# A graph-network kernel: one two-input VectorE instruction for compare, weight and count, and gathers issued ten pairs ahead at the end

### Which function is being tuned?

```
h = silu(edge_scalars @ fc_w1 / sqrt(8)); weight = h @ fc_w2 / sqrt(64)
gs, gv = f_s[edge_src], f_v[edge_src]
...
mid = segment_sum(edge_feat, edge_dst, num_segments=N) / sqrt(16)
c_s, c_v = lin2(mid)
angle = 0.1 * (mid_s @ lin3_w) / sqrt(96) * node_attr
out = layernorm(x + cos(angle) * self_connection(x) + sin(angle) * conv)
```

### Which lines change?

Five things change in the edge stage.

1. L610 and L620 become one instruction per tile, a `scalar_tensor_tensor`: (destinations equal own) times weight, written to `same_sb`, with the sum of the row in `later_cnt`. The matrices in `same_sb` are now weighted. The first 128 columns of `weight_sb` are 1 on and above the diagonal, the last 128 are 2^-8. So the matmul of L349 gives sums up to and with the row itself instead of the whole tile's, which for the last row of a destination is the same, and the carried sum comes in times 2^-8.
2. To balance that, `lin2` is scaled by 2^-8 and `is_last` is 0 or 2^8. The powers of two are exact.
3. The bounds of the two comparisons change, since the row now counts itself: above 1 and below 2. `is_last` is made by a `scalar_tensor_tensor` with a small constant tile `back`, where it was a `tensor_scalar`.
4. `same_done` takes the place of `cnt_done`; the tile `junk_sb` and one wait go.
5. `TAIL` goes from 8 to 10.

```diff
--- before.py
+++ after.py
@@ -17,7 +17,8 @@
 X_RING = 48
 GATHER_SEMS = 16
 AHEAD = 60
-TAIL = 8
+TAIL = 10
+HANDED = 2.0 ** -8
 SLOTS = 4
 CHUNK = 4
 ROUNDS = 2
@@ -85,6 +86,7 @@
             column += columns
         ident_sb, weight_sb, fc_w1_sb, fc_w2_sb, lin1_a_sb, lin1_b_sb, lin2_a_sb, lin2_b_sb, sc_a_sb, sc_b_sb = views
         half_pi = sb("half_pi", [P, 1])
+        back = sb("back", [P, 2])
         minus_half = sb("minus_half", [P, BATCH * G])
 
         dst_f = sb("dst_f", [P, NT])
@@ -122,7 +124,6 @@
         pt_sb = edge(2 * 4 * P).rearrange("p (s c) -> p s c", s=2)
         vq_sb = edge(2 * MU * 3).rearrange("p (j c d) -> p j c d", j=2, d=3)
         same_sb = edge(SLOTS * 2 * 2 * P).rearrange("p (s j e) -> p s j e", s=SLOTS, j=2)
-        junk_sb = edge(2 * 2 * P).rearrange("p (j e) -> p j e", j=2)
         later_cnt = edge(2 * 2).rearrange("p (s j) -> p s j", s=2)
         shift_sb = edge(2 * 2).rearrange("p (s j) -> p s j", s=2)
         e8_sb = edge(ROUNDS * CHUNK * P)[0:2 * EDGE_S, :].rearrange("p (s k e) -> p s k e", s=ROUNDS, k=CHUNK)
@@ -176,8 +177,8 @@
         h_done, xt_copied, f_copied, pt_copied = sem("h_done"), sem("xt_copied"), sem("f_copied"), sem("pt_copied")
         out_copied, comb_copied = sem("out_copied"), sem("comb_copied")
         q_done, prod_done, feat_done = sem("q_done"), sem("prod_done"), sem("feat_done")
-        same_done, row_done = sem("same_done"), sem("row_done")
-        tm_done, ts_done, vq_done, cnt_done, spare_done = (sem(n) for n in ("tm_done", "ts_done", "vq_done", "cnt_done", "spare_done"))
+        row_done = sem("row_done")
+        tm_done, ts_done, vq_done, same_done, spare_done = (sem(n) for n in ("tm_done", "ts_done", "vq_done", "same_done", "spare_done"))
         last_done = sem("last_done")
         xn_in = [sem(f"xn_in{s}") for s in range(LOADED)]
         xl_in = [sem(f"xl_in{s}") for s in range(LOADED)]
@@ -254,6 +255,7 @@
         def _(pool):
             pool.memset(zeros[:, :], 0.0).then_inc(zeroed_tile, 1)
             pool.memset(half_pi[:, :], math.pi / 2).then_inc(prep, 1)
+            pool.memset(back[:, :], 1.0 / HANDED).then_inc(prep, 1)
             pool.memset(minus_half[:, :], -0.5).then_inc(prep, 1)
 
             pool.iota(spare_row[:, :], pattern=[[0, NPAIR], [P, 2]], base=NODES, channel_multiplier=1).then_inc(prep, 1)
@@ -516,7 +518,7 @@
                     if (a + 1) % CHUNK == 0 and (a + 1) // CHUNK + 1 < CHUNKS and (a + 1) // CHUNK + 1 >= ROUNDS:
                         load_scalars((a + 1) // CHUNK + 1)
 
-            act.wait_ge(prep, 3)
+            act.wait_ge(prep, 4)
 
             def copy_transposed(g):
                 act.wait_ge(xnt_ready, g + 1)
@@ -573,7 +575,7 @@
             s64, s32 = 1.0 / math.sqrt(NS), 1.0 / math.sqrt(MU)
             s96 = 1.0 / math.sqrt(NS + MU) / math.sqrt(NEIGHBORS)
             for w, s in ((fc_w2_sb, s64), (lin1_a_sb[0:NV, :], s32), (lin1_a_sb[NV:P, :], s64), (lin1_b_sb, s64), (sc_a_sb[0:NV, :], s32), (sc_a_sb[NV:P, :], s64), (sc_b_sb, s64),
-                         (lin2_a_sb, s96), (lin2_b_sb, s96)):
+                         (lin2_a_sb, s96 * HANDED), (lin2_b_sb, s96 * HANDED)):
                 last = nc.vector.tensor_scalar(w[:, :], w[:, :], s, None, ALU.mult)
             last.then_inc(chain, 1)
             dve.wait_ge(chain, 1)
@@ -587,7 +589,7 @@
             dve.wait_ge(idx_in, 32)
             nc.vector.tensor_copy(dst_f[:, :], dst_i[:, :]).then_inc(chain, 1)
             dve.wait_ge(chain, 3)
-            dve.wait_ge(prep, 3)
+            dve.wait_ge(prep, 4)
             nc.vector.tensor_tensor(to_spare[:, :], spare_row[:, :], dst_f[:, :], ALU.subtract).then_inc(chain, 1)
             dve.wait_ge(chain, 4)
 
@@ -607,20 +609,15 @@
                     wait(dve, comb_ready, 2 * (d - SLOTS) + 3)
                     for j in range(2):
                         r = d % CHUNK * 2 + j
-                        last = nc.vector.tensor_scalar(same_sb[:, d % SLOTS, j, :].rearrange("p (b e) -> p b e", b=2),
-                                                       dstrow_sb[:, chunk % ROUNDS, r:r + 2, :],
-                                                       dst_f[:, 2 * d + j:2 * d + j + 1], None, ALU.is_equal)
+                        last = nc.vector.scalar_tensor_tensor(
+                            same_sb[:, d % SLOTS, j, :], dstrow_sb[:, chunk % ROUNDS, r:r + 2, :].rearrange("p b e -> p (b e)"),
+                            dst_f[:, 2 * d + j:2 * d + j + 1], weight_sb[:, :], ALU.is_equal, ALU.mult,
+                            accum_out=later_cnt[:, d % 2, j:j + 1])
                     last.then_inc(same_done, 1)
                     dve.wait_ge(vq_done, d + 1)
                     nc.vector.tensor_tensor(o[:, :, 0:NV], o[:, :, 0:NV],
                                             vq_sb[:, :, :, :].rearrange("p j c o -> p j (c o)"),
                                             ALU.add).then_inc(feat_done, 1)
-                    dve.wait_ge(same_done, d + 1)
-                    for j in range(2):
-                        last = nc.vector.tensor_tensor_reduce(
-                            out=junk_sb[:, j, :], in0=same_sb[:, d % SLOTS, j, :], in1=weight_sb[:, :], scale=1.0,
-                            scalar=0.0, op0=ALU.mult, op1=ALU.add, accum_out=later_cnt[:, d % 2, j:j + 1])
-                    last.then_inc(cnt_done, 1)
                 if k < NPAIR:
                     dve.wait_ge(gathered[k % GATHER_SEMS], (k // GATHER_SEMS + 1) * 32)
                     nc.vector.tensor_tensor(q_sb[:, k % SLOTS, :, :], ea4_sb[:, 2 * k:2 * k + 2, :],
@@ -628,12 +625,12 @@
                                                 "p (j o) -> p j o", o=1).to_broadcast([P, 2, 4]),
                                             ALU.mult).then_inc(q_done, 1)
                 if d >= 0:
-                    dve.wait_ge(cnt_done, d + 1)
-                    nc.vector.scalar_tensor_tensor(shift_sb[:, d % 2, :], later_cnt[:, d % 2, :], 0.0,
+                    dve.wait_ge(same_done, d + 1)
+                    nc.vector.scalar_tensor_tensor(shift_sb[:, d % 2, :], later_cnt[:, d % 2, :], 1.0,
                                                    to_spare[:, 2 * d:2 * d + 2], ALU.is_gt, ALU.mult
                                                    ).then_inc(spare_done, 1)
-                    nc.vector.tensor_scalar(is_last[:, 2 * d:2 * d + 2], later_cnt[:, d % 2, :], 1.0, None,
-                                            ALU.is_lt).then_inc(last_done, 1)
+                    nc.vector.scalar_tensor_tensor(is_last[:, 2 * d:2 * d + 2], later_cnt[:, d % 2, :], 2.0,
+                                                   back[:, :], ALU.is_lt, ALU.mult).then_inc(last_done, 1)
                 if k < NPAIR:
                     f, q = f_sb[:, k % 2, :, :], q_sb[:, k % SLOTS, :, :]
                     w = W[:, :, 0:NW]
@@ -866,8 +863,7 @@
         "sc_a": sc_a,
         "sc_b": np.concatenate([two_tiles(sc_w0[P - NV:])] * 2),
         "ident": np.eye(P, dtype=f32),
-        "weight": np.where(np.arange(2 * P)[None, :] < P, (np.arange(2 * P)[None, :] > order[:, None]) * 1.0,
-                           1.0 / (2 * P)).astype(f32),
+        "weight": np.concatenate([np.triu(np.ones((P, P))), np.full((P, P), HANDED)], axis=1).astype(f32),
     }
     constants = np.concatenate([np.pad(values[name], ((0, P - shape[0]), (0, 0)))
                                 for name, shape in CONSTANTS.items()], axis=1)
```

### Where does the old version spend its time?

How to read it: one execution, slowest core, us unless ns; L and a number is a source line. 1 busy time by engine, 2 the same in 40 slices (tenths; PEclk the granted TensorE clock), 3 DMA queues, 4 the chain that set the end, 5 groups by cost and what they waited for, 6 DMA issues and landing times.

```text
span 1722.1 us, 29145 instructions
## 1 busy us (share of the span) xinstructions
PE 1342.6 (78%) x8524; PEld 1186.4 (69%) x8524; DVE 1076.2 (62%) x4942; ACT 828.7 (48%) x1911; POOL 1373.9 (80%) x1004
## 2 busy tenths in 40 slices
PE   7999999999976767777677777777764577677873
PEld 5888888888866667666676666666663466566663
DVE  4888888888844544455444554454442687677785
ACT  3666666666633333333343333333332246666668
POOL 7777888787888888888777887888875698988885
PEclk9999999999989888889887888988887788888886
DMA  9993444444444444444444444444446856876853
GB/s 374 386 330 95 77 77 84 83 78 76 79 77 63 64 77 64 65 78 62 63 71 68 64 64 77 64 63 80 62 63 159 332 189 226 316 289 254 314 205 153
DMA packets 115195, 235.21 MB, mean 137 GB/s; under 512 B 17312, under 2 KB 77408, under 8 KB 111456
## 3 DMA queue, kind: packets, MB, share of 16 engines
q0 software_dynamic: 75264, 64.68, 27.0%
q1 hardware_dynamic: 28512, 137.15, 20.7%
q10 hardware_dynamic: 11264, 31.52, 5.5%
HBM read 135.88 MB, written 97.40 MB: 135 GB/s over the span
## 4 chain that ended last, share of the span: by engine, by line
PE 33%; DMA 24%; POOL 15%; issue 15%; DVE 7%; ACT 4%; SPq 1%; POOLq 0%; ACTq 0%; DVEq 0%
DMA acc<-shared,row_sb 10%; DMA shared<-acc 8%; POOL acc L285 7%; POOL x_shared L272 6%; DMA x_shared<-x_odd,src_sb 6%; PE OC L366 5%; PE OC L349 4%; PE OC L353 4%; PE XTZ L406 4%; PE FPT L385 3%; PE OC L368 3%; ACT shared L546 2%; PE XTZ L401 2%; PE W L394 2%; PE FPT L387 2%
## 5 line engine op out<-in xcount | busy, mean ns | idle before, releaser
L285 POOL DMA_INDIRECT acc<-shared,row_sb x392 | 636.4, 1623 | 152.6 <-issue 93.2
L642 DVE TENSOR_TENSOR shared<-shared 128x192 f32<-128x192 f32 x196 | 70.5, 359 | 494.5 <-ACT shared L507 494.4
L406 PE MATMUL XTZ<-constants_sb,x_shared 128*128 128x128 f32 x588 | 120.8, 320 | 225.3 <-DMA x_shared<-x_odd,src_sb 220.1
L272 POOL DMA_INDIRECT x_shared<-xa,src_sb x196 | 220.1, 1123 | 60.1 <-issue 43.0
L272 POOL DMA_INDIRECT x_shared<-x_odd,src_sb x196 | 202.6, 1034 | 59.7 <-issue 49.9
L406 PEld LDWEIGHTS XTZ<-constants_sb,x_shared 128*128 128x128 f32 x588 | 67.8, 154 | 255.5 <-DMA x_shared<-x_odd,src_sb 242.3
L366 PE MATMUL OC<-constants_sb,shared 128*128 128x193 f32 x784 | 235.4, 387 | 0.0
L515 ACT COPY shared<-XTZ 128x384 f32<-128x384 f32 x196 | 93.7, 478 | 284.3 <-PE XTZ L406 284.1
L349 PE MATMUL OC<-shared 128*128 128x161 f32 x784 | 202.8, 344 | 2.5 <-ACT shared L479 2.1
L546 ACT ACTIVATE shared<-shared,shift,rstd 128x160 f32<-128x160 f32 x392 | 170.4, 510 | 52.1 <-DVE shift L741 52.1
L353 PE MATMUL OC<-shared 128*128 128x161 f32 x782 | 194.4, 334 | 0.0
(11 more groups left out here) (81 smaller groups left out, 2992.0 us busy)
## 6 DMA issues: line engine op xcount, KB each, us to landing
acc<-xnt_zeros SPq DMA_DIRECT2D x50, 644.0 KB, 6.3
out<-shared SPq DMA_DIRECT2D x98, 320.0 KB, 5.1
dstrow_sb<-dst_rows ACTq DMA_DIRECT2D x49, 576.0 KB, 4.1
x_shared<-xa SPq DMA_DIRECT2D x12, 2254.0 KB, 8.6
shared<-acc SPq DMA_DIRECT2D x12, 2254.0 KB, 15.4
acc<-shared,row_sb POOLq DMA_INDIRECT x392
x_shared<-x_last SPq DMA_DIRECT2D x12, 448.0 KB, 9.3
x_shared<-xa SPq DMA_DIRECT2D x2, 1610.0 KB, 8.4
```

Of the source, the lines that this page charges most:

```text
L272: pool.indirect_dma_start(out=x_sb[:, slot, j * ROWA:(j + 1) * ROWA], out_offset=None, in_=(xa, x_odd)[j], in_offset=bass.IndirectOffsetOn ...
L285: pool.indirect_dma_start(out=acc, out_offset=bass.IndirectOffsetOnAxis(ap=row_sb[:, t:t + 1], axis=0), in_=comb_sb[:, k % RING, j, :], in ...
L406: last = nc.tensor.transpose(XT[:, b * P:(b + 1) * P], x_sb[:, a % X_RING, column:column + P], ident_sb[:, :])
```

### What were the times without the change?

| | |
|---|---|
| median of three runs | 1715.38 us (1714.41 to 1716.37) |
| profiled execution, its own time | 1723.96 us |
| its span, first to last instruction | 1722.1 us |
| mean granted TensorE clock | 0.880 |
| PE, DVE, ACT, POOL busy | 1342.6, 1076.2, 828.7, 1373.9 us |
| first scatter starts, last gather starts, last scatter starts | 166.1, 1289.8, 1333.1 us |

### Did it help?

Faster: a run takes 1.4% less time than it did.

The changed kernel takes **1689.55 us** (median of four runs, 1685.71 to 1692.64), the kernel before 1714.89 beside it: ratio 0.9856, interval 0.9828 to 0.9883, 25 us less. The forecast was 1672, with a range from 1660 to 1709: the side was right, the gain was 60% of the forecast.

A forecast was written before the change was run, and what follows sets the result against it. POOL's descriptor jobs were taken to bound the edge stage. -49 us of lengthenings, +5 of returned waits and +1 for the tail gave -43; 1715.4 - 43 = 1672 us, range 1660 to 1709.

The forecast's parts named there:

- What bounds: Edge stage: POOL, writing descriptors for 392 scatters and 392 gathers back to back, sets the pace; DVE has slack.
- 52 us of lengthenings: POOL's 784 scatter and gather jobs take 1059 us where alone they need 1007; the 52 us sit on the path.
- The custom multiply-and-sum of L620 does; 39 of the 52 us on L620.: DVE's L620 holds POOL's jobs while it runs and causes 39 of the 52 us by which they are too long.
- The 13 us put on L610, L635 and the rest: The remainder of the 52 us, put on DVE's one-input TENSOR_SCALARs L610 and L635 and on unnamed causes.
- A two-input instruction does not as such.: On DVE, two inputs alone do not hold POOL: a scatter beside L642 took the plain 1.55 us.
- -49 us: POOL's lengthenings removed by the new compare: the 39 us and most of the 13 go, 3 are kept.
- +5 and +1 us given back: +5: a tenth of 49 returns as scatters' waits; +1: four more scatters behind the last gather, through TAIL 10.
- The first rival: The new compare holds POOL as L620 did; only L610's and L635's 13 us go, less 1 or 2: 1704 us, chance 0.20.
- The rule on ports: Two SBUF inputs on DVE take the shared port only against a GpSimd operation reading SBUF; judged contradicted by L642.
- The slower rival: The new compare runs at half rate and holds POOL: 1733 to 1786 us, say 1760, chance 0.09.
- 418 ns for L612: Time of each new compare on DVE, taken from L620, which has the same inputs, columns and sum.
- The profiler's 8.6 us: The profiled execution, 1724.0 us, lies 8.6 above the runs' median; taken as profiler cost and carried over.

The follow-up runs named there:

- the doubled counts: The kernel before with a second pair of L620 into spare tiles, directly ahead of the first: 1720.74 us, ratio 1.0039.
- the run with plain TENSOR_TENSORs: The changed kernel with compare and weight as plain two-input TENSOR_TENSORs and the count by a TENSOR_REDUCE: 1868.49 us, ratio 1.0877.

### Why was the prediction right or wrong?

- **What bounds.** Right. POOL's jobs are the path: 33.0 us of them went, the last scatter ended 30.4 us earlier.
- **52 us of lengthenings.** Right, and the best step: where an experiment of the edge stage moved this sum, the time followed, and where it didn't, the time stayed, but for the 5 us of the doubled counts. Plain arithmetic on two kinds of row (a job alone, the group's total) found it.
- **"The custom multiply-and-sum of L620 does; 39 of the 52 us on L620."** This is the step that failed. Another instruction in its place holds as much (56.3 us), twice as many L620 hold no longer (51.2), and with the same L620 behind another neighbour 15.2 are left. The hit that I read the earlier trace rows was real, but L615 ran directly ahead of the two L620, and I read the two as the cause and skipped the addition: the scatter at 1245.43 asked at 1245.73, when the addition was running and no L620 was. The 39 us themselves were the right size, for the stretch of the addition and the counts: 33 of them fell on jobs that asked between the start of the addition and that of the first L620. The 13 us put on L610, L635 and the rest were 5.5 on the compares and nothing on L635; the small instructions L626, L632 and L647 took the remainder.
- **Luck.** The sign and the range held, but the reason given for the gain was not what made it. The new instruction was chosen as one that doesn't hold POOL; it does. The time fell because the change happened to take the counts away from behind the addition as well.
- **"A two-input instruction does not as such."** Wrong as put. L642 doesn't, but the addition L615, of the same kind and size, does, and so does L612. One row without a hit says that this instruction in this place doesn't hold, and all jobs bear that out: 35 asked while L642 was the latest to have started, and none was over 0.01 us too long. The name of the operation alone doesn't tell which instruction holds; what does is open.
- **-49 us.** Measured -33. I kept 3 us of lengthenings and 19 were left: L612 itself makes two windows of 0.25 to 0.30 us, the addition two more.
- **+5 and +1 us given back.** Measured +2.6 in idle time ahead of the jobs, the four moved scatters among it. This can't be told from the forecast: in four profiles of kernels with the old stretch and the old tail that idle time lay between 265 and 272 us.
- **The first rival** (the new compare holds as L620 did, 1704 us) was half right: it does hold, and as L620 would in its place. It costs little there because the windows stay short.
- **The rule on ports.** The traces showed POOL's descriptor jobs held by a TENSOR_SCALAR with one tile of input (windows of 0.25 and 0.18 us), by the addition and by L612, and not by L642 and the reduces. The Trainium skill ("SBUF — State Buffer", section "SBUF: two separate sides") has two SBUF inputs of DVE shut out only a GpSimd operation that reads SBUF. The section has a second case, DVE in one of its two-port modes, which may cover the TENSOR_SCALAR; no run here shows in which mode it ran. As a way to say which two-input instruction holds, the rule doesn't fit these rows: L615 and L642 both have two inputs in SBUF, and one holds. The measurement decides.
- **The slower rival**, half rate. L612 takes 477 ns, not 680, and the same instruction on fp32 takes 422 against 418 of the custom one. The Trainium skill's halving ("Vector Engine (DVE) Microarchitecture Reference", section "Points that are easy to get wrong") is not seen with an accumulator either. The side condition of that rival was sound, though: the loss does grow with the square of the window. It showed in the run with plain TENSOR_TENSORs, at +153 us: one window of 1.78 us, 2.3 times as long as the old one, and 215 us of lengthenings for 52.
- **418 ns for L612.** 477 measured. Off the path, so it cost nothing in itself; it is the int32 input.
- **The profiler's 8.6 us.** Wrong. I took the gap between the profiled execution and the median for a cost of the profiler. The changed kernel's profiled execution lies 0.9 us below its median, and those of the twelve experiments between 5.8 below and 10.5 above theirs. So that gap was a long draw: 9.5 of the 17 us between 1672 and 1690. The other 7.7 are the terms above (+16 of lengthenings, -3 of waits, -5 of node stage).
- **Small slips of the sums.** With all 52 us gone, 1715.4 gives 1663, not 1662; and +17 and +70 us give 1732 and 1785, not 1733 and 1786. Nothing hangs on them.
- **TAIL.** Right: the last gather ended 39 us earlier, the tail is 8.3 longer, the sum is nothing.

### What carries over to other kernels?

Where an engine's jobs are longer than alone, add up "measured less alone" over the whole stage first. Then lay all jobs against the other engine's instructions before naming a culprit, since a single hit names whatever runs in the middle of it. The order of instructions on an engine with slack can be worth as much as removing them: here moving one addition gave the gain of a rewritten stage. A profiled execution is one draw: carry differences, and give the offset to the median a range instead of a value.
